# Small VectorE operations taken out of their chains, the third norm as a product with centred weights, and new written orders, in a four-layer graph network

## The chip, the cores and the metric

The kernel runs on one core of one Trainium2 chip. The metric is the time of one execution on the device in microseconds (us), lower is better. The median of three runs of the kernel before is 962.05 us (960.94 to 962.09).

## The reference, cut to what matters

Sixteen graphs of 512 nodes with 128 features pass four layers; all share one 512x512 adjacency matrix. After each layer the rows are layer-normed, with the layer's input added first.

```python
def _layernorm(x, axis=-1, eps=1e-05):
    m = jnp.mean(x, axis=axis, keepdims=True)
    v = jnp.var(x, axis=axis, keepdims=True)
    return (x - m) / jnp.sqrt(v + eps)

x = _layernorm(x + L0(x))   # L0: 5 steps of a gated recurrent unit over messages adj @ h
x = _layernorm(x + L1(x))   # L1: attention: softmax over rows of leaky(e_src_i + e_dst_j), masked by adj; elu
x = _layernorm(x + L2(x))   # L2: x W0 + (A x) W1 + (A^2 x) W2 + (A^3 x) W3, A = adj
x = _layernorm(x + L3(x))   # L3: e = p_i + q_j, normed by the mean and variance of the whole 512x512,
                            #     times adj plus adj, leaky, softmax over columns, gather, sigmoid
```

In L1 the softmax is shifted by the row's largest score; in L3 the pair scores are the sum of two columns (x @ a_i and x @ a_j), so their mean and variance come from the two columns alone.

## The kernel before, in words

A graph is four tiles (NT = 4) of 128 nodes. The work falls into two parts.

**The first part** (to about 550 us) is L0. Four graphs stand in four slots and the loops run over 4 groups of graphs, 5 steps and 4 slots; `slots(...)` interleaves the stages of neighbouring slots on each engine. Beside each slot, `beside` puts a piece of other work on VectorE: the mask in group 0 (`mask_part`), the first norm of the group before in the later ones (`norm_part`). In the last step of a group neither is done.

**The second part** is L1 to L3 for the 16 graphs. Each engine has a list of stages written out by hand as `ticks(engine, opening, steady, closing)`: an opening, one steady list that is repeated for t = 5 to 11, each entry with a lag (it does graph t - lag), and a closing. An engine does its list in that order and waits at each stage for semaphores. So graphs overlap: while TensorE gathers for one graph, VectorE scores the next but two. On the lists:

- VectorE: `scores` (row maxima of L1's scores, one operation for each of four tiles), `shifts` (five small operations), `probabilities`, `row_inverse`, `scaled_rows`, `elu_relu`, `elu_residual`, `moments_of(b, i)` and `normalise(b, i)` (norm i = 1, 2, 3 after L1, L2, L3), `pair_terms`, `pair_spread`, `pair_variance`, `column_terms`, `edge_scores`, `column_shifts`, `leaky`, `column_inverse`, `centres`, `sigmoid_residual`; `last_group` does the first norm of the last three graphs.
- TensorE: `prob_turns` and its like (transposes), `attend`, `once` (A x), `weigh` (weights w_cheb), `twice` (A^2), `pair_means`, `pair_row`, `pair_sums`, `gather`.
- ScalarE: exponentials (`line_exps`, `edge_exp`), copies out of PSUM, `normed`, `shares`, `sigmoid`, `normalise(b, 3)`.
- GpSimd: `root` and `pair_root`, a power of -1/2 for each norm, and `x2_low`.

VectorE does not order its own instructions where one reads what the one before wrote, so the kernel links them. `moments_of` has two such links (statistics of four tiles, their aggregate, variance plus epsilon), and short chains use

```python
class Chain:
    def link(self, instruction):
        self.n += 1
        instruction.then_inc(self.sem, 1)
        self.eng.wait_ge(self.sem, self.at * self.per + self.n)
```

The third norm (i = 2, after L2) reads the result of `weigh` and `twice` in PSUM and does (x - mean) * rstd in four operations of 128x128, one for each tile.

## Time and profile before

| | |
|---|---|
| median of 3 runs | 962.05 us |
| the profiled execution: its time, its span | 964.1 us, 962.3 us |
| TensorE busy | 914.2 us, 95% |
| VectorE busy | 841.6 us, 87% |
| ScalarE busy | 672.4 us, 70% |
| GpSimd busy | 100.8 us, 10% |
| mean granted TensorE clock | 0.984 of full |

Busy times of engines overlap. A busy TensorE is one with a matmul in flight: matmuls are pipelined, a record lasts from its start to a modelled end, and the next one starts before that, so the distance from start to start says what a matmul takes from the engine, and its duration does not. On VectorE too a record lasts longer than the distance to the next start. Where an instruction reads what the one before it writes, the next start comes after the end.

### The profile page before, as it was taken

What the parts mean: (1) busy time and instruction counts of PE and PEld (TensorE: products, weight loads), DVE (VectorE), ACT (ScalarE), POOL (GpSimd) and SP (SyncE); (2) the same over time, 40 slices, a digit from 0 to 9 for tenths busy, and PEclk for the clock granted to TensorE, in tenths of its full rate; (3) what the DMA queues carried; (4) which work ended last, traced back from release to release, by engine and by line L of the source; (5) the groups of instructions that cost most, each with busy time, mean ns of one, the idle gap of its engine ahead of it and who ended that gap; (6) DMA issues with size and microseconds to landing.
All of it is one profiled execution on the core that took longest, in us unless ns stands there. A gap on an engine that the chain in (4) does not pass through costs nothing.

```text
span 962.3 us, 16282 instructions
## 1 busy us (share of the span) xinstructions
PE 914.2 (95%) x5230; PEld 786.4 (82%) x5230; DVE 841.6 (87%) x2525; ACT 672.4 (70%) x1241; POOL 100.8 (10%) x100
## 2 busy tenths in 40 slices
PE   8999999999999999999999889999999999999954
PEld 6888888888888888888888568899999989998844
DVE  5888888888888888888888887999999999999883
ACT  4666666666666666666666476788888888887655
POOL 0000000000000000000000112122222221222220
PEclk9999999999999999999999999999999999999976
DMA  9000001000010000000000000000000000000000
GB/s 341 15 1 0 0 12 33 1 0 0 0 33 11 0 0 0 15 29 1 0 0 0 1 1 1 1 13 12 13 12 13 12 12 13 1 13 12 23 12 33
DMA packets 6823, 16.55 MB, mean 17 GB/s; under 512 B 752, under 2 KB 752, under 8 KB 6256
## 3 DMA queue, kind: packets, MB, share of 16 engines
q1 hardware_dynamic: 6768, 15.87, 4.6%
q8 instruction: 28, 0.46, 0.2%
q14 instruction: 27, 0.22, 0.1%
HBM read 11.67 MB, written 4.19 MB: 16 GB/s over the span
## 4 chain that ended last, share of the span: by engine, by line
PE 57%; DVE 32%; issue 4%; ACT 4%; POOL 2%; DMA 1%; SPq 0%; POOLq 0%; ACTq 0%; DVEq 0%
PE bank L374 8%; PE bank L375 8%; PE bank L377 8%; PE bank L422 6%; PE bank L424 6%; PE bank L423 6%; PE bank L367 4%; PE bank L369 4%; PE bank L382 4%; PE bank L368 4%; DVE stats L1005 4%; DVE edge L1264 4%; DVE state L1152 3%; DVE state L1175 3%; DVE edge L1249 3%
## 5 line engine op out<-in xcount | busy, mean ns | idle before, releaser
L374 PE MATMUL bank<-adjT_hi,hN 128*128 128x512 f32 x380 | 150.2, 395 | 1.0 <-issue 1.0
L375 PE MATMUL bank<-adjT_lo,hN 128*128 128x512 f32 x380 | 148.7, 391 | 0.0
L1380 POOL TENSOR_TENSOR rstd<-var_eps,minus_half 128x4 f32<-128x4 f32 x64 | 69.4, 1085 | 738.2 <-DVE var_eps L1020 700.5
L716 ACT ACTIVATE work<-bank,bias_r 128x512 f32<-128x512 f32 x80 | 55.2, 690 | 108.1 <-PE bank L424 108.1
L377 PE MATMUL bank<-adjT_hi,hN 128*128 128x512 f32 x380 | 101.9, 390 | 0.0
L374 PEld LDWEIGHTS bank<-adjT_hi,hN 128*128 128x128 f32 x380 | 72.0, 189 | 15.9 <-issue 1.3
L687 ACT ACTIVATE mT_hi<-bank 128x512 fp32r<-128x512 f32 x80 | 47.9, 599 | 52.9 <-PE bank L377 52.9
L375 PEld LDWEIGHTS bank<-adjT_lo,hN 128*128 128x128 f32 x380 | 71.9, 189 | 14.6
L377 PEld LDWEIGHTS bank<-adjT_hi,hN 128*128 128x128 f32 x380 | 71.3, 188 | 15.0
L1120 DVE TENSOR_TENSOR work<-work,state 128x512 f32<-128x512 f32 x80 | 55.4, 692 | 26.3 <-ACT work L725 26.2
L640 PE MATMUL bank<-yN,edge 128*128 128x128 f32 x480 | 60.2, 286 | 15.9 <-ACT yN L845 15.8
L640 PEld LDWEIGHTS bank<-yN,edge 128*128 128x128 f32 x480 | 57.5, 200 | 19.1 <-ACT yN L845 19.0
L422 PE MATMUL bank<-mT_hi,w_hi 128*128 128x512 f32 x160 | 69.3, 433 | 0.0
L921 DVE TENSOR_TENSOR hN<-bank,hN 128x512 fp32r<-128x512 f32 x64 | 44.3, 692 | 27.7 <-ACT hN L687 27.7
L687 ACT ACTIVATE parts<-work 128x512 fp32r<-128x512 f32 x80 | 50.7, 633 | 20.0 <-DVE work L1111 20.0
L424 PE MATMUL bank<-mT_lo,w_hi 128*128 128x512 f32 x160 | 62.9, 393 | 0.0
L921 DVE TENSOR_TENSOR parts<-work,parts 128x512 fp32r<-128x512 f32 x80 | 55.4, 692 | 8.6 <-ACT parts L687 0.9
L423 PE MATMUL bank<-mT_hi,w_lo 128*128 128x512 f32 x160 | 62.7, 392 | 0.0
L562 PE MATMUL bank<-gatN,work 128*128 128x128 f32 x480 | 60.2, 276 | 0.7 <-ACT work L687 0.7
L711 ACT ACTIVATE work<-bank,bias_z 128x512 f32<-128x512 f32 x80 | 55.2, 690 | 6.4 <-PE bank L424 2.7
L1111 DVE SCALAR_TENSOR_TENSOR work<-work,state 128x512 f32<-128x512 f32 x80 | 55.4, 692 | 4.5 <-ACT work L716 2.1
L562 PEld LDWEIGHTS bank<-gatN,work 128*128 128x128 f32 x480 | 56.8, 192 | 1.2 <-ACT work L687 0.9
(251 smaller groups left out, 2357.3 us busy)
## 6 DMA issues: line engine op xcount, KB each, us to landing
state<-x_tr SPq DMA_DIRECT2D x16, 256.0 KB, 2.8
out<-x_all SPq DMA_DIRECT2D x16, 256.0 KB, 2.0
x_all<-x_nat SPq DMA_DIRECT2D x3, 1024.0 KB, 13.8
x_all<-x_nat SPq DMA_DIRECT2D x4, 256.0 KB, 7.5
adjT<-adj_tr SPq DMA_DIRECT2D x4, 256.0 KB, 5.0
edge<-adj_nat SPq DMA_DIRECT2D x1, 1024.0 KB, 9.8
work<-temp_pack SPq DMA_DIRECT2D x1, 512.0 KB, 7.8
work<-temp_pack SPq DMA_DIRECT2D x1, 384.0 KB, 7.1
```

Source lines behind the costliest of these rows:

```text
L374: mm(psum, xN_hi[:, j, :], aT_hi[:, j, :], start=(j == 0), stop=False)
L375: mm(psum, xN_hi[:, j, :], aT_lo[:, j, :], start=False, stop=False)
L377: last = mm(psum, xN_lo[:, j, :], aT_hi[:, j, :], start=False, stop=(j == NT - 1))
L422: mm(psum, wt_hi, mv_hi, start=start, stop=False, skip_group_check=True)
L423: mm(psum, wt_lo, mv_hi, start=False, stop=False, skip_group_check=True)
L424: return mm(psum, wt_hi, mv_lo, start=False, stop=stop, skip_group_check=True)
L562: last = mm(line(b).out[:, i * D:(i + 1) * D], line(b).turned[j][:, i * P:(i + 1) * P], of_graph(gatN)[:, j, 0:D], start=(j == 0), stop=(j ...
L640: last = mm(own.pairs[:, i * D:(i + 1) * D], own.edge[j][:, i * P:(i + 1) * P], own.yN[:, j, :], start=(j == 0), stop=(j == NT - 1))
L687: return nc.scalar.activation(dst, src, ACT.Copy)
L921: return tt(dst, whole, hi.bitcast(F32), ALU.subtract)
L1111: stt(rh[:, slot.i], tr[:, slot.i], 1.0, hT[slot.s], ALU.add, ALU.mult).then_inc(rh_ready, 1)
L1380: nc.gpsimd.tensor_tensor(rstd[i][:, :], var_eps[i][:, :], minus_half[:, :], ALU.pow).then_inc(rstd_ready[i], 1)
```

## The change

It has four edits:

1. Each chain becomes several stages of their own: `shifts` becomes `row_maxima`, `row_shifts`, `shifts`; `pair_spread` becomes `pair_centre`, `pair_apart`, `pair_spread`; `column_terms` becomes `column_norms`, `column_terms`; `column_shifts` becomes `column_minima`, `column_shifts`; `moments_of` becomes `row_stats`, `row_means`, `row_spread`. Each waits for the semaphore of the one before. In `row_shifts` one scalar_tensor_tensor takes the place of `s_leak` and a maximum of two tensors.
2. The four weights of L2 have their mean over the output features taken out, once (`centre_weights`: three VectorE operations in the last step of group 0), so that x3 before its norm has mean zero and `normalise(b, 2)` is one product of two tiles at a time with a broadcast rstd.
3. `weigh(0)` waits for the centred weights, and `probabilities(b, 0)` for `row_inverse` of the graph before.
4. The lists of all four engines are new. In the steady list `attend` now has lag 3, `x2_turn` 4, `once`, `weigh` and `twice` 5, `gather` 6 (before: 2, 3, 3, 3, 4, 5).

```diff
-            def row_moments(b, i):
+            def row_means(b, i):
+
                 wait(dve, norm_chain[i], 2 * b + 1)
                 if not isinstance(b, int):
                     carry(0)
                 for t in range(NT):
                     last = nc.vector.bn_aggr(moments[i][:, t, :], stats[i][:, t, :])
                 last.then_inc(norm_chain[i], 1)
+
+            def row_spread(b, i):
+
                 wait(dve, norm_chain[i], 2 * b + 2)
...
+                if i == 2:
+                    for h, bank_of_pair in enumerate((edges(b).low, edges(b).high)):
+                        pair = slice(2 * h, 2 * h + 2)
+                        last = tt(of_graph(x3N)[:, pair, :],
+                                  bank_of_pair[:, :].rearrange("p (t k d) -> p t k d", k=2, d=D)[:, :, 1],
+                                  rstd[2][:, pair].unsqueeze(2).to_broadcast([P, 2, D]), ALU.mult)
+                    last.then_inc(norm_done[2], 1)
+                    return
...
+            def centre_weights(slot):
+
+                powers = w_cheb[:, :].rearrange("p (k d) -> p k d", d=D)
+                if slot.s == 1:
+                    dve.wait_ge(temp_read, 1)
+                    nc.vector.tensor_reduce(w_mean[:, :], powers, mybir.AxisListType.X, ALU.add).then_inc(weights_centred, 1)
+                if slot.s == 2:
+                    dve.wait_ge(weights_centred, 1)
+                    ts(w_mean[:, :], w_mean[:, :], 1.0 / D, None, ALU.mult).then_inc(weights_centred, 1)
+                if slot.s == 3:
+                    dve.wait_ge(weights_centred, 2)
+                    tt(powers, powers, w_mean[:, :].unsqueeze(2).to_broadcast([P, 4, D]),
+                       ALU.subtract).then_inc(weights_centred, 1)
...
+            def row_maxima(b):
+
+                wait(dve, scores_ready, b + 1)
+                wait(dve, projection_copied, b + 1)
+                tt(line(b).s_max[:, :], of_graph(gatN)[:, :, D], line(b).row_max[:, :], ALU.add).then_inc(maxima_ready, 1)
+
+            def row_shifts(b):
+
+                wait(dve, maxima_ready, b + 1)
+                on = line(b)
+                stt(on.shift[:, :], on.s_max[:, :], SLOPE, on.s_max[:, :], ALU.mult, ALU.max).then_inc(row_shift_ready, 1)
+
             def shifts(b):
 
+                wait(dve, row_shift_ready, b + 1)
                 on = line(b)
                 own = of_graph(gatN)[:, :, D]
-                c = Chain(dve, shift_chain, 3, b)
-                wait(dve, scores_ready, b + 1)
-                wait(dve, projection_copied, b + 1)
-                c.link(tt(on.s_max[:, :], own, on.row_max[:, :], ALU.add))
-                c.link(ts(on.s_leak[:, :], on.s_max[:, :], SLOPE, None, ALU.mult))
-                c.link(tt(on.shift[:, :], on.s_max[:, :], on.s_leak[:, :], ALU.max))
-                c.close()
                 tt(on.bias_1[:, :], own, on.shift[:, :], ALU.subtract)
```

The steady list of VectorE, before and after:

```diff
-                  ((last_group, 1, 1), (pair_terms, 4, 0), (pair_terms, 4, 1), (probabilities, 1, 0),
-                   (last_group, 1, 2), (sigmoid_residual, 5), (pair_spread, 4), (probabilities, 1, 1),
-                   (pair_variance, 4), (moments_of, 5, 3), (column_terms, 4), (last_group, 1, 3),
-                   (probabilities, 1, 2), (scaled_rows, 2), (edge_scores, 4, 0), (probabilities, 1, 3),
-                   (edge_scores, 4, 1), (last_group, 1, 4), (last_group, 2, 6), (elu_relu, 2),
-                   (edge_scores, 4, 2), (last_group, 1, 5), (elu_residual, 2), (edge_scores, 4, 3),
-                   (leaky, 4, 0), (column_shifts, 4), (leaky, 4, 1), (leaky, 4, 2), (row_inverse, 1),
-                   (last_group, 0, 0), (leaky, 4, 3), (moments_of, 2, 1), (column_inverse, 4),
-                   (centres, 5, 3), (moments_of, 3, 2), (normalise, 2, 1), (scores, 0), (normalise, 3, 2),
-                   (shifts, 0)),
+                  ((leaky, 6, 3), (scores, 2), (column_inverse, 6), (row_maxima, 2), (row_shifts, 2),
+                   (row_spread, 4, 1), (shifts, 2), (row_stats, 5, 2), (row_means, 5, 2),
+                   (row_spread, 5, 2), (normalise, 4, 1), (probabilities, 2, 0), (normalise, 5, 2),
+                   (pair_terms, 5, 0), (pair_terms, 5, 1), (probabilities, 2, 1), (sigmoid_residual, 6),
+                   (last_group, 4, 0), (pair_centre, 5), (pair_apart, 5), (scaled_rows, 3),
+                   (probabilities, 2, 2), (pair_spread, 5), (last_group, 3, 4), (last_group, 4, 2),
+                   (probabilities, 2, 3), (last_group, 4, 6), (elu_relu, 3), (pair_variance, 5),
+                   (row_stats, 6, 3), (column_norms, 5), (last_group, 4, 3), (column_terms, 5),
+                   (row_means, 6, 3), (last_group, 2, 1), (last_group, 4, 5), (elu_residual, 3),
+                   (row_spread, 6, 3), (edge_scores, 5, 0), (edge_scores, 5, 1), (row_stats, 3, 1),
+                   (centres, 6, 3), (edge_scores, 5, 2), (edge_scores, 5, 3), (leaky, 5, 0),
+                   (column_minima, 5), (row_means, 3, 1), (column_shifts, 5), (leaky, 5, 1),
+                   (row_inverse, 2), (leaky, 5, 2)),
```

The steady list of TensorE after, and two pieces of ScalarE's: the stretch that stands about `sigmoid` in its steady list, and the end of its closing list.

```diff
+                  ((pair_means, 6), (once, 5), (pair_sums, 6), (prob_turns, 3), (pair_row, 6),
+                   (x1_turn, 2), (prob_turn_2, 3), (prob_turn_3, 3), (weigh, 5), (project, 2),
+                   (attend, 3, 0), (near_row, 2), (twice, 5), (attend, 3, 1), (attend, 3, 2), (gather, 6),
+                   (attend, 3, 3), (x2_turn, 4), (adj_square, 6)),
...
+                  ((line_exps, 2, 0), (x2_high, 4), (line_exps, 2, 1), (sigmoid, 6), (line_exps, 2, 2),
...
-                   (edge_exp, 14, 3), (normalise, 13, 3), (shares, 14), (edge_exp, 15, 0),
-                   (edge_exp, 15, 1), (edge_exp, 15, 2), (edge_exp, 15, 3), (shares, 15), (adj2_rows, 14),
-                   (sigmoid, 14), (sigmoid, 15), (adj2_rows, 15), (normalise, 14, 3), (normalise, 15, 3)))
...
+                   (edge_exp, 14, 3), (shares, 14), (edge_exp, 15, 0), (edge_exp, 15, 1),
+                   (edge_exp, 15, 2), (edge_exp, 15, 3), (normalise, 13, 3), (shares, 15), (sigmoid, 14),
+                   (sigmoid, 15), (normalise, 14, 3), (normalise, 15, 3)))
```

In the opening, `probabilities(0, 2)` and `probabilities(0, 3)` now stand ahead of `scores(1)`, `prob_cols` of graph 0 ahead of `line_exps` of graph 1, and wide stages stand between `row_spread(0, 1)` and `normalise(0, 1)`, where nothing stood before. At the end of VectorE's closing list `row_stats(14, 2)` follows `column_inverse(13)` with no wait for GpSimd in front of it, and the statistics of `normalise(13, 3)` are drawn out past the edge scores of graph 15.

## Rows read from the trace of the kernel before

**Rows 1.** The page: busy time, and granted clock in 40 slices.

```profile
PE 914.2 (95%) x5230; PEld 786.4 (82%) x5230; DVE 841.6 (87%) x2525; ACT 672.4 (70%) x1241; POOL 100.8 (10%) x100
...
PEclk9999999999999999999999999999999999999976
```

**Rows 2.** Windows: length, then busy of PE, PEld, DVE, ACT, POOL, clock.

```profile
40.00:537.00 497.00, 497.00 (x2333) 410.58 (x2332) 433.03 (x794) 323.73 (x525) 12.12 (x12) 1.00 0.02 7
...
614.00:885.00 271.00, 262.91 (x1988) 246.50 (x1987) 262.89 (x1180) 233.15 (x488) 59.16 (x58) 1.00 0.03 11
...
924.00:962.30 38.30, 13.32 (x80) 12.64 (x80) 22.23 (x100) 19.99 (x46) 5.90 (x6) 0.64 0.05 21
```

**Rows 3.** Critical chain from 540 us on: start, length, what.

```profile
614.07 0.79 DVE stats L1005 x4
...
659.17 0.79 DVE stats L1005 x4
...
885.04 0.80 DVE stats L1005 x4
```

**Rows 4.** Waits from 640 to 840 us: total, times, longest.

```profile
ACT sgN L852 <- PE bank L640: 11.9, 8, 1.7
...
PE bank L640 <- ACT yN L845: 3.5, 7, 0.5
```

**Rows 5.** PE timeline: start, length, instruction, idle and releaser.

```profile
662.07 0.62 PE L522 MATMUL bank<-keep,gatN 128*128 128x128 f32 x4
663.20 3.84 PE L640 MATMUL bank<-yN,edge 128*128 128x128 f32 x32 [0.50 <-ACT yN L845]
666.79 0.48 PE L374 MATMUL bank<-adjT_hi,hN 128*128 128x512 f32 x1
```

**Rows 6.** DVE timeline of the same tick.

```profile
665.53 1.37 DVE L1046 TENSOR_SCALAR work<-bank,moments,rstd 128x128 f32<-128x128 f32 x4
666.81 0.16 DVE L1163 TENSOR_TENSOR s_max_a<-gatN,row_max_a 128x4 f32<-128x4 f32 x1
...
667.21 0.16 DVE L1165 TENSOR_TENSOR shift_a<-s_max_a,s_leak_a 128x4 f32<-128x4 f32 x1
667.40 0.16 DVE L1167 TENSOR_TENSOR bias_a<-gatN,shift_a 128x4 f32<-128x4 f32 x1
667.49 0.15 DVE L1168 SCALAR_TENSOR_TENSOR bias_s_a<-gatN,shift_a 128x4 f32<-128x4 f32 x1
...
674.06 0.68 DVE L1187 TENSOR_TENSOR rl<-bank,row_inv_a 128x512 f32<-128x512 f32 x1
674.66 0.68 DVE L1249 CUSTOM_DVE_ANT_0 edge<-scaled,adjT 128x512 f32<-128x512 f32 x1
```

**Rows 7.** DVE timeline of the opening.

```profile
577.58 1.12 DVE L1046 TENSOR_SCALAR x2N<-x2pre,moments,rstd 128x128 f32<-128x128 f32 x4 [1.12 <-POOL rstd L1380]
```

**Rows 8.** DVE timeline of the end.

```profile
916.89 0.16 DVE L1031 SCALAR_TENSOR_TENSOR centre<-moments,rstd 128x4 f32<-128x4 f32 x1 [1.12 <-POOL rstd L1380]
...
930.68 0.16 DVE L1215 TENSOR_REDUCE pq_mean_b<-bank 128x2 f32<-128x8 f32 x1
```

**Rows 9.** ACT timeline of the end.

```profile
939.91 1.63 ACT L757 ACTIVATE x_all<-x4pre,centre,rstd 128x128 f32<-128x128 f32 x4
941.45 1.27 ACT L845 ACTIVATE yN<-work,col_inv_a 128x128 f32<-128x128 f32 x4
```

**Rows 10.** PE timeline of the end.

```profile
924.09 0.36 PE L618 MATMUL bank<-pq_cols_a,mean_of 128*128 128x8 f32 x2 [0.78 <-ACT sgN L852]
...
942.77 6.58 PE L640 MATMUL bank<-yN,edge 128*128 128x128 f32 x32 [10.88 <-ACT yN L845]
949.19 3.74 PE L640 MATMUL bank<-work,state 128*128 128x128 f32 x32
```

**Rows 11.** DVE timeline in the last step of group 0.

```profile
143.93 0.69 DVE L921 TENSOR_TENSOR hN<-x_all,hN 128x512 fp32r<-128x512 f32 x1
145.28 0.69 DVE L1120 TENSOR_TENSOR work<-work,state 128x512 f32<-128x512 f32 x1 [0.67 <-ACT work L725]
```

More of the change, by code:

```diff
@@ L269, in ticks @@
                 run(stage, b, args)
-        LINE_SMALL = "row_max s_max s_leak shift bias_1 bias_s row_sum row_inv"
+        LINE_SMALL = "row_max s_max shift bias_1 bias_s row_sum row_inv"
         EDGE_SMALL = "col_max col_neg col_shift c_norm c_one pq_mean pq_squares e_var e_rstd col_sum col_inv"
@@ L1021, in row_moments @@
                 done.then_inc(var_ready[i], 1)
+            def row_moments(b, i):
+                row_means(b, i)
+                row_spread(b, i)
             def moments_of(b, i):
@@ L1083, in beside @@
                     normalise(B - S, 0)
+                if slot.last and isinstance(slot.group, int) and slot.group == 0:
+                    centre_weights(slot)
                 if not slot.last and not isinstance(slot.step, int):
@@ L1173, in probabilities @@
                 wait(dve, exps_ready, b * NT + t + 1)
+                if t == 0:
+                    wait(dve, row_inv_ready, line_held(b))
                 own = line(b)
@@ L1236, in pair_terms, with column_norms @@
                     last.then_inc(pq_cols_ready, 1)
-            def column_terms(b):
-                c = Chain(dve, columns_chain, 1, b)
-                wait(dve, pair_rstd_ready, b + 1)
-                wait(dve, pq_cols_ready, b + 1)
-                c.link(ts(edges(b).c_norm[:, :], edges(b).pq_dev[:, :, 1], edges(b).pq_mean[:, 0:1], edges(b).e_rstd[:, :], ALU.subtract, ALU.mult))
-                c.close()
+            def column_norms(b):
+                wait(dve, pair_rstd_ready, b + 1)
+                own = edges(b)
+                ts(own.c_norm[:, :], own.pq_dev[:, :, 1], own.pq_mean[:, 0:1], own.e_rstd[:, :], ALU.subtract,
+                   ALU.mult).then_inc(column_norm_ready, 1)
+            def column_terms(b):
+                wait(dve, column_norm_ready, b + 1)
                 ts(edges(b).c_one[:, :], edges(b).c_norm[:, :], 1.0, None, ALU.add).then_inc(columns_ready, 1)
```

439 lines of the change are left out of this document (237 added, 202 removed).

## Prediction

> **What bounds the kernel now.** I read the page first. TensorE is busy for 95% of the span and VectorE for 87%, and TensorE's granted clock is full except in the last two slices of 40 [rows 1]. An average over parts that differ says little, so I cut the span by windows. In the first part TensorE is busy for all of its 497 us and VectorE for 433 [rows 2]: TensorE sets that part. Between 614 and 885 us both stand at 263 of 271 us [rows 2], and there the views must say which of the two waits for the other. The chain of waits answers: from 614 to 885 us it runs almost wholly over VectorE, and passes the statistics of the norm after L1 at 614.07 and, twelve graphs on, at 885.04 [rows 3]. So one graph (a tick) takes (885.04 - 614.07) / 12 = 22.58 us, and VectorE sets it. VectorE's own timeline of a tick has next to no wait in it.
>
> How far is TensorE from it? In its timeline of the same tick only one wait is seen, ahead of `gather`. The 32 records of `gather` start over 666.79 - 663.20 = 3.59 us, so a record takes 0.112 us from the engine; the four transposes before it, from 662.07 on, need 0.45 us, and `gather` starts at 663.20: the gap is 0.68 us [rows 5]. The list of waits has this one 7 times in 200 us, 3.5 us together [rows 4], and the window's unused 8.1 us over 12 ticks are 0.67 each [rows 2]. So TensorE needs about 22.58 - 0.7 = 21.9 us a tick. That number caps what a faster VectorE can bring here.
>
> **What the change takes off VectorE.** A small operation that reads what the one before wrote starts about 0.20 us after it (666.81 to 667.21 are two such steps, 667.21 to 667.40 a third); one that reads older data starts 0.09 us after (667.40 to 667.49) [rows 6]. A link thus costs 0.20 - 0.09 = 0.11 us. I counted in the steady list the places where a stage stands right behind the one that it reads. Before there are 13: three in `shifts`, two in `pair_spread`, one each in `column_terms` and `column_shifts`, six in the three norms. After there are 6 (`row_shifts`, `row_means` and `row_spread` of norm 2, `pair_terms` behind `normalise(5, 2)`, `pair_apart`, `column_terms`), and two more with only one small operation between, of which I count 0.04 us each. That is 7 x 0.11 - 2 x 0.04 = 0.69 us. The operation `s_leak` itself goes: 0.09 us.
>
> The third norm takes 666.81 - 665.53 = 1.28 us in four operations [rows 6]. Its two successors of 128x256 are in no row. A product of the same kind, PSUM times a broadcast column, takes 0.60 us from start to start for 512 elements (674.06 to 674.66), and an old 128-element operation 0.32 [rows 6]. Bounds for 256 elements are half of the first, 0.30, and midway by length between the two, 0.41; I take 0.34, near the first, as it is the same instruction and source. So 2 x 0.34 = 0.68 against 1.28: 0.60 us less (0.46 to 0.68).
>
> Together 0.69 + 0.09 + 0.60 = 1.38 us a tick (1.2 to 1.5), which puts VectorE's tick at 22.58 - 1.38 = 21.2 us. That is under TensorE's 21.9. **The bound moves to TensorE**, and of 1.38 us only 0.7 can show. Two engines at 97 and 100% of a tick with lists in fixed order will still make each other wait at times: I take 22.0 us a tick, a gain of 0.58, over 12 ticks 7.0 us (at the floor 8.2; with a gain of 0.2 each, 2.4). ScalarE has room: 233 of 271 us [rows 2].
>
> A rule of the Trainium skill speaks against this. The rows just given say that a link costs 0.11 us. "VectorE: DVE Perf Modes", section "The DRAIN you can't avoid", says that every VectorE operation is followed by a flush of the pipe whether or not a semaphore stands between, that "the semaphore costs nothing extra here", and so that one should cut the number of operations and not the waits. By that rule the 0.69 us would not be there. By that rule, the trace disagrees.
>
> **Opening, 537 to 614 us.** `normalise(0, 1)` waits 1.12 us for GpSimd's power, right behind its variance, and that of graph 1 likewise [rows 7]; after, `scores(2)` or a stage like it stands between. Graph 0's exponentials, its products and its transposes go ahead of graph 1's. Both sit on the chain of the first graph. Against it stands that `adj_square(1)` now runs between `attend(0)` and the transposes of graph 1, 8 records of 512 columns. Bounds: nothing, and 2 x 1.12 plus some 2 us of reordering, 4.2; I take 2.0.
>
> **Between 885 and 924 us** TensorE has one wait of the same kind left, so 0.5 us.
>
> **End, 924 to 962 us.** TensorE is all but idle, at a clock of 0.64 [rows 2]. It has waited 10.88 us when `gather(14)` starts, and this takes 949.19 - 942.77 = 6.42 us where the same 32 records took 3.59 at full clock [rows 5, 10]: it runs at the lower of the clock's two levels, 1.2 GHz, after the idle time. That penalty stays, since the idle time stays. What leads to 942.77 gets shorter in two ways. ScalarE does `normalise(13, 3)` ahead of `shares(14)`, 941.45 - 939.91 = 1.54 us [rows 9]; after, it stands behind the exponentials of graph 15, where `gather(14)` covers it. If that cover went, the 1.54 us would be back, but `gather(15)` waits for `gather(14)` at least as long. Second, VectorE: `normalise(15, 2)` is 0.6 us shorter, and the statistics of norm 3 of graph 13 leave the stretch before `pair_centre(15)` at 930.68 [rows 8] in part (two links and two small stages, 0.6 us), and `pair_variance(14)` moves ahead. I count 1.5 us of it. And the wait of 1.12 us for GpSimd that now stands ahead of `row_stats(14, 2)` at 916.89 [rows 8] goes, but TensorE's `gather(13)` and the ScalarE operation behind it, which end at 924.09 [rows 10], come later, so it brings nothing by itself. Sum 3.0 us; bounds 1.5 (the ScalarE move alone) and 4.5.
>
> **Added work.** `centre_weights` puts one reduction, one small operation and one product over 128x512 in slots of the last step of group 0. VectorE waits 0.67 us for ScalarE in each such slot, just where they stand [rows 11], and a 512-element operation takes 0.60 from start to start [rows 6]. Cost nothing; uncovered it would be 1.4 us once. The new waits of `weigh(0)` and of `probabilities(b, 0)` are for things done long before (`row_inverse` stands three stages ahead of the next tick): nothing. No transfer is moved; stores follow the last norm as before.
>
> **Sum.** 7.0 + 2.0 + 0.5 + 3.0 = 12.5 us. From the profiled execution's own time, 964.1 (span 962.3), that is 951.6; this execution lies 2.05 us above the median of the runs, so the forecast for the median is 962.05 - 12.5 = 949.5 us. Its own range, from the bounds: gains of 8.2 + 4.2 + 0.5 + 4.5 = 17.4 and 2.4 + 0 + 0.5 + 1.5 = 4.4 do not all meet; 945 to 953.5.
>
> **Rivals.**
>
> *The new lists keep a gap on TensorE.* The old list has its gap of 0.7 us at one place that VectorE's pace put there; a new list can have another, say at `pair_means` or `prob_turns`. For it speaks that two full engines leave no slack; against it that every hand-over now has a tick more lag for `once` and `gather`. At 22.4 us a tick the 12 ticks bring 2.2 us, and the sum is 2.2 + 2.0 + 0.5 + 3.0 = 7.7: 954.4 us (952 to 957.5).
>
> *Links cost nothing by themselves.* Then VectorE saves 0.09 + 0.60 = 0.69 us and needs 21.9, the same as TensorE. Both at one load give me 22.3 us a tick, 3.4 us in all, and 1 us less in the opening and the end: 962.05 - (3.4 + 1.5 + 0.5 + 2.5) = 954.2 us. This is the rule of the Trainium skill's page "VectorE: DVE Perf Modes" told above. The 0.20 against 0.09 us in one and the same chain speaks against it.
>
> *The norm does not get cheaper.* If the two products cost 1.28 us as before, VectorE needs 21.8 and TensorE still 21.9. The steady part hardly moves: about 951 us. I give it little, and its time lies in the forecast's range.
>
> *Slower: `sigmoid` comes too late for `pair_means`.* `pair_means` of the next graph waits for the tanh of the last, since both use one PSUM bank. Before, `once` stands between `gather` and `pair_means`; after, only `attend(3, 3)` and `x2_turn`, 8 + 4 records of 0.112 us = 1.35 us, in which the 0.6 us tanh must run. ScalarE was there early before: it waited for `gather` 8 times, 11.9 us, at most 1.7 [rows 4]. After, `sigmoid` stands behind a pair of exponentials that wait for `shifts` on VectorE. While it is late everything behind `pair_means` on TensorE is late: `once`, the transposes, `weigh`. If ScalarE comes to it x us late, TensorE loses x - 0.6 a tick. Slower than before is reached when the tick grows by more than 5.5 / 12 = 0.46 us over 22.58, so at 23.05, at x = 1.8 us. With x = 2.3 the tick is 23.6: 12 x 1.0 lost, 5.5 gained, 968.5 us.
>
> **Chances.** Forecast (with the norm that is not cheaper) 0.57; a gap kept 0.21; links free 0.08; slower 0.12, and 0.02 for a tick so near 23 us that it cannot be told from before. From 952.5 to 957.5 lie the second and third, so the range 944 to 957.5 leaves out the slower side and a little on both ends, 0.2 in all. About 0.2% (1.9 us) is what can be told from no change: faster 0.85, same 0.03, slower 0.12.
>
> **What would show it.** The statistics after L1 recur every 21.9 to 22.1 us and not 22.58; VectorE's waits grow from near nothing to 0.6 us or more a tick, and the chain of waits runs over TensorE. Third norm: two records that start 0.34 us apart. Small operations with a wide one between start 0.09 us after what stands before them. At the end, `gather(14)` starts 3 us sooner counted from 924.09's instruction, still at the lower clock. Wrong would be a chain that still runs over VectorE at 22 us or more (the savings mis-sized), a wait of TensorE's ahead of `pair_means` (the slower rival), or a first part that ends later than before (`centre_weights` uncovered).

## The result and the profile after

The kernel after takes 956.14 us (median of 5 runs, 954.68 to 957.48), the kernel before 962.05 in the same session (5 runs, 960.9 to 962.5): a ratio of 0.9935, 95% interval 0.9924 to 0.9947. I had forecast 949.5. The gain is 5.9 us where I counted 12.5. The profiled execution of after took 957.48 us, with a span of 955.7; that of before has 962.3.

The page of after, busy time by engine and the granted clock, as in [rows 1]:

```profile
PE 913.8 (96%) x5230; PEld 787.1 (82%) x5230; DVE 832.7 (87%) x2480; ACT 670.9 (70%) x1241; POOL 104.0 (11%) x100
...
PEclk9999999999999999999999999999999999999986
```

Windows of after, those of [rows 2] and then the second cut in two (length, busy of PE, PEld, DVE, ACT, POOL, clock, DMA share, GB/s):

```profile
40.00:537.00 497.00, 497.00 (x2333) 410.62 (x2332) 434.20 (x797) 323.71 (x525) 12.11 (x12) 1.00 0.02 7
614.00:885.00 271.00, 265.32 (x2019) 250.25 (x2018) 259.64 (x1153) 234.74 (x495) 64.31 (x59) 1.00 0.03 11
...
614.00:753.00 139.00, 138.68 (x1072) 132.33 (x1071) 136.07 (x611) 124.29 (x267) 33.62 (x31) 1.00 0.03 12
753.00:885.00 132.00, 126.64 (x949) 117.92 (x948) 123.58 (x545) 110.45 (x228) 30.69 (x28) 1.00 0.03 10
```

The same two windows of before:

```profile
614.00:753.00 139.00, 135.99 (x1039) 128.49 (x1037) 136.19 (x623) 121.50 (x258) 30.99 (x32) 1.00 0.03 11
753.00:885.00 132.00, 126.93 (x950) 118.02 (x950) 126.70 (x559) 111.65 (x231) 28.17 (x27) 1.00 0.03 11
```

The first part did not move, so `centre_weights` is free: VectorE has 1.2 us more of work there, TensorE none. TensorE's idle time went from 3.0 to 0.3 us up to 753 us, and from 5.1 to 5.4 behind it. The steady list repeats only for t = 5 to 11. Where it ends, the gain per graph ends too.

To say where the time went I count from `project(0)`, which starts at 551.25 us in both profiled executions (in the experiments between 549.2 and 551.5), and take the starts of `gather`:

| stretch | before | after | gained | forecast |
|---|---|---|---|---|
| `project(0)` to `gather(0)` | 66.74 | 69.75 | -3.0 | +2.0 |
| `gather(0)` to `gather(6)` | 135.61 | 132.03 | +3.6 | +7.5 with the next row |
| `gather(6)` to `gather(13)` | 165.97 | 163.66 | +2.3 | (in the row above) |
| `gather(13)` to the end | 42.73 | 39.01 | +3.7 | +3.0 |

The steady tick is 22.00 us, as forecast. By these stretches the opening is what is most wrong: 5.0 us of the 5.9 by which I missed the profiled gain of 6.6. But the stretches do not hold the same work. Ahead of `gather(0)` TensorE has 396 matmul records in before and 412 in after, and between `gather(6)` and `gather(13)` 1184 and 1168: the new lists do 16 records of `attend` earlier, since in a tick three of its four `attend` pieces now stand ahead of `gather` and not one. At 0.112 us each these are 1.8 us (an estimate). Counted with the same work the opening loses 1.2 us and not 3.0, and the stretch from `gather(6)` to `gather(13)` gains 0.5 and not 2.3.

**The opening.** TensorE's timeline of after, with the idle time ahead of an instruction and its releaser:

```profile
600.13 0.63 PE L383 MATMUL bank<-keep,x2N 128*128 128x128 f32 x4 [1.35 <-DVE work L1062]
602.42 0.39 PE L621 MATMUL bank<-pq_cols_a,mean_of 128*128 128x8 f32 x2 [1.67 <-DVE pq_cols_a L1288]
```

Ahead of these, VectorE and GpSimd:

```profile
588.45 0.69 DVE L1254 SCALAR_TENSOR_TENSOR x2pre<-ex,x2pre 128x512 f32<-128x512 f32 x1 [2.89 <-ACT ex L796]
...
600.02 0.85 DVE L1288 CUSTOM_DVE_ANT_0 product<-work,a_i_row 128x128 f32<-128x128 f32 x1
...
599.45 1.27 POOL L1485 TENSOR_TENSOR hN<-x2N,hN 128x512 fp32r<-128x512 f32 x1 [0.64 <-ACT hN L691]
```

and windows of 5 us behind them, of after:

```profile
600.00:605.00 5.00, 3.20 (x14) 2.54 (x15) 4.95 (x26) 3.81 (x7) 0.72 (x1) 0.87 0.00 0
605.00:610.00 5.00, 5.00 (x33) 4.51 (x32) 2.34 (x8) 3.06 (x6) 0.55 (x1) 0.79 0.00 2
```

and of before:

```profile
600.00:605.00 5.00, 4.58 (x39) 4.27 (x39) 4.86 (x28) 3.64 (x6) 0.70 (x1) 1.00 0.00 0
605.00:610.00 5.00, 5.00 (x32) 4.52 (x31) 4.22 (x15) 3.70 (x6) 0.93 (x1) 1.00 0.01 2
```

The chain of graph 0 did come forward, but graph 1 was pushed back for it: its norm after L1 starts at 597.59 against 592.89. On ScalarE `elu_exp(1)` stands behind all `prob_cols(2)`, hence VectorE's wait of 2.89 us. TensorE waits 3.0 us in two places. The second wait is for `pair_terms(0)`, whose first operation, at 600.02, lasts 0.85 us instead of its usual 0.28 while GpSimd's `x2_low` runs. Behind the waits TensorE's granted clock is 0.87 and 0.79: part of those ten microseconds ran at the lower level, 1.2 GHz. Worked out from these two windows, that costs 5 x 0.13 + 5 x 0.21 = 1.7 us of its work. In before the clock stays at 1.00.

**The steady tick.** VectorE's timeline of after:

```profile
665.96 0.68 DVE L1221 SCALAR_TENSOR_TENSOR state<-work 128x512 f32<-128x512 f32 x1
666.57 0.75 DVE L1062 TENSOR_TENSOR work<-bank,rstd 128x256 f32<-128x256 f32 x2
667.36 0.86 DVE L1288 CUSTOM_DVE_ANT_0 product<-work,a_i_row 128x128 f32<-128x128 f32 x1
668.15 0.08 DVE L1288 DVE_READ_ACCUMULATOR2_ANT pq_cols_a<- 128x1 f32 x1
668.15 0.28 DVE L1288 CUSTOM_DVE_ANT_0 product<-work,a_i_row 128x128 f32<-128x128 f32 x1
...
684.69 0.16 DVE L1198 TENSOR_TENSOR s_max_a<-gatN,row_max_a 128x4 f32<-128x4 f32 x1
684.89 0.16 DVE L1204 SCALAR_TENSOR_TENSOR shift_a<-s_max_a 128x4 f32<-128x4 f32 x1
684.97 0.16 DVE L1029 TENSOR_SCALAR var_eps<-moments 128x4 f32<-128x4 f32 x1
```

and GpSimd's:

```profile
666.79 1.28 POOL L1485 TENSOR_TENSOR hN<-x2N,hN 128x512 fp32r<-128x512 f32 x1 [0.65 <-ACT hN L691]
```

The new norm takes the VectorE slot from 666.57 to about 667.3, the 2 x 0.34 that I had counted, and a small operation that reads old data starts 0.08 us after the one before it, a linked one 0.20: both as forecast against [rows 6]. But the first of eight equal `pair_terms` operations lasts 0.86 us instead of 0.28, and it ends, at 668.22, 0.15 us after GpSimd's `x2_low` (666.79 + 1.28 = 668.07). VectorE is held up for 0.58 us, about what the norm had saved. Set against the usual duration of the same operation, the VectorE operations that overlap an `x2_low` show twelve such hold-ups in after, 9.2 us together: one in the opening, one in each of six steady ticks and five in the closing (5.2 us). (The expectations below count ten and 7.1 us; two of the closing, at 795.06 and 840.64, are missing there.) Before has four, 2.4 us, none of them in its steady stretch. The chain of waits of after has this hold-up as a piece of its own, in the place of the VectorE chain of [rows 3]:

```profile
639.92 1.47 PE bank L609 x13
641.48 0.90 DVE stats L1010 x4
...
644.65 0.68 DVE work L1062 x2
645.35 0.08 DVE product L1288
645.43 0.71 issue
646.14 0.08 DVE pq_cols_a L1288
...
650.53 0.62 DVE state L1221 x2
651.20 1.09 PE bank L539 x8
```

So the tick of 22.00 us is not TensorE's own need, which I took it for: it is a loop from `twice` over the norm, `pair_terms` and `probabilities` on VectorE back to `prob_turns` on TensorE.

**The end.** TensorE's timeline of after, as in [rows 10]:

```profile
921.21 0.36 PE L621 MATMUL bank<-pq_cols_a,mean_of 128*128 128x8 f32 x2 [0.78 <-ACT sgN L856]
...
936.41 6.32 PE L643 MATMUL bank<-yN,edge 128*128 128x128 f32 x32 [9.46 <-ACT yN L849]
942.57 3.74 PE L643 MATMUL bank<-work,state 128*128 128x128 f32 x32
```

and ScalarE's, as in [rows 9]:

```profile
939.10 1.63 ACT L761 ACTIVATE x_all<-x4pre,centre,rstd 128x128 f32<-128x128 f32 x4
940.63 1.26 ACT L849 ACTIVATE work<-work,col_inv_b 128x128 f32<-128x128 f32 x4
```

From the `pair_means` of graph 14 to `gather(14)` it is 15.20 us, before 18.68: 3.5 us less, still at the lower clock (942.57 - 936.41 = 6.16 us). `normalise(13,3)` at 939.10 now lies under `gather(14)`, as forecast.

### The profile page after: what moved, and what is told of

It is laid out like the page before. It is cut to its first block, busy times and chain, and to the rows that moved or that the text cites. A ratio compares the mean times of both kernels' runs of the same rounds, so it can differ in the third digit from the quotient of the medians.

```text
span 955.7 us, 16235 instructions
## 1 busy us (share of the span) xinstructions
PE 913.8 (96%) x5230; PEld 787.1 (82%) x5230; DVE 832.7 (87%) x2480; ACT 670.9 (70%) x1241; POOL 104.0 (11%) x100
## 4 chain that ended last, share of the span: by engine, by line
PE 74%; DVE 16%; ACT 4%; issue 4%; POOL 1%; DMA 1%; SPq 0%; POOLq 0%; ACTq 0%; DVEq 0%
PE bank L375 8%; PE bank L378 8%; PE bank L376 8%; PE bank L423 6%; PE bank L425 6%; PE bank L424 6%; PE bank L383 4%; PE bank L609 4%; PE bank L368 4%; PE bank L370 4%; PE bank L369 4%; PE bank L643 2%; PE bank L595 2%; PE bank L597 2%; PE bank L539 2%
## 5 line engine op out<-in xcount | busy, mean ns | idle before, releaser
L1474 POOL TENSOR_TENSOR rstd<-var_eps,minus_half 128x4 f32<-128x4 f32 x64 | 73.3, 1147 | 742.6 <-DVE var_eps L1029 701.1
L1162 DVE SCALAR_TENSOR_TENSOR work<-work 128x512 f32<-128x512 f32 x80 | 55.4, 692 | 2.7
```

Source lines behind the costliest of these rows:

```text
L1474: nc.gpsimd.tensor_tensor(rstd[i][:, :], var_eps[i][:, :], minus_half[:, :], ALU.pow).then_inc(rstd_ready[i], 1)
```

## The experiments

Each was run 4 to 12 times beside the kernel before on one chip. Ratios are to before, so 0.9935 is where the kernel after stands. "Relative" times count from `project(0)`. They stand in the order of the questions.

**1. What is each part of the change worth?** The third norm put back, weights not centred, all lists kept:

```diff
-                if i == 2:
-                    for h, bank_of_pair in enumerate((edges(b).low, edges(b).high)):
...
-                    centre_weights(slot)
```

> The changed kernel, but the third norm again as four subtract-and-multiply operations, weights not centred. My theory: VectorE has 0.8 us of slack a tick beside TensorE's 22.0, the old norm takes 0.53 us of it (1.28 instead of 0.75 us), so the steady tick stays at 22.0 to 22.1 us and the whole at 956 to 957.5 us (changed kernel: 956.1). Rival, the product is what brought the gain: the tick goes to 22.5 us and the whole to 962 us.

Measured 961.67 us, ratio 0.9985 (0.9974 to 0.9995), steady tick 22.04. The tick was right and the whole was not: the new stages and lists together are worth 1.4 us, the product norm 4.8. Little of that lies in the tick, where the hold-up eats it: 3.0 us lie in the closing (`gather(6)` to `gather(13)` takes 166.7 us against 163.7), 0.9 in the opening, 0.6 in the six ticks. The other way round, before with the product norm alone:

```diff
+                if i == 2:
+                    for h, bank_of_pair in enumerate((edges(b).low, edges(b).high)):
...
+                    pe.wait_ge(weights_centred, 3)
```

> The kernel before with the old lists and chains, and only the third norm as a product with centred weights. VectorE sets the tick there. My theory: it needs 0.53 us less, so the tick goes from 22.58 to 22.05 us, 12 ticks bring 6.4 us, the end 0.5: 955 us, as good as the whole change. Rival, the gain needs the new lists (TensorE's gap stays where the old list puts it): 960 to 962 us.

Measured 957.84 us, 0.9947 (0.9934 to 0.9961): one edit in the old lists gives nearly all of the change's gain. But the steady tick is 22.52 and not 22.05. From its start to the next operation the norm takes 0.66 us here and 1.28 in before, so the product takes 0.6 us off VectorE (the 0.53 of the expectation set a duration against a distance between starts). No operation is held up in this kernel's steady stretch, and still the tick moved by only 0.06, so VectorE did not set the old tick alone. The chain of waits of this kernel runs from `project` over ScalarE's copies `gatN` and `yN` to `gather`, and TensorE's timeline has the old gap in front of it:

```profile
662.15 3.84 PE L643 MATMUL bank<-yN,edge 128*128 128x128 f32 x32 [0.50 <-ACT yN L848]
```

**2. Was the gap ahead of `gather` a second bound?** `attend(2,1)` moved to fill it, with the product norm and without:

```diff
-                  ((twice, 4), (prob_turn_3, 2), (project, 1), (attend, 2, 0), (near_row, 1), (gather, 5),
-                   (once, 3), (pair_means, 4), (x2_turn, 3), (attend, 2, 1), (pair_sums, 4), (pair_row, 4),
+                  ((twice, 4), (prob_turn_3, 2), (project, 1), (attend, 2, 0), (near_row, 1), (attend, 2, 1), (gather, 5),
+                   (once, 3), (pair_means, 4), (x2_turn, 3), (pair_sums, 4), (pair_row, 4),
```

> The kernel before with the product norm, and in TensorE's steady list attend(2,1) moved from behind x2_turn to ahead of gather, so that 0.9 us of work lies where TensorE waited 0.5 to 0.7 us for yN. My theory: with the product norm the old tick (22.52) is held by a loop of project, ScalarE's copies gatN, its shares and gather; with the gap filled TensorE has no wait, and the tick is 21.9 to 22.1, over some 7 ticks 3 us off 957.8: about 954.8. Rival: gather, and so sigmoid and pair_means of the next graph, only come later by as much, VectorE waits, and the tick stays at 22.4 or more, near 958.

> The kernel before with only that move of attend(2,1), the old norm in four operations kept. If VectorE too needs the old tick, as my prediction read it, filling TensorE's gap brings nothing or next to nothing: 22.5 to 22.6 us a tick, about 963. Rival: VectorE had slack all along and only the loop over ScalarE held the tick; then it falls to 22.0 to 22.2 and the whole to about 959.5.

With the product 956.28 us, 0.9933 (0.992 to 0.9945), tick 22.38; without it 962.28, 0.9999 (0.999 to 1.0008), tick 22.57. With the old norm, filling TensorE's gap brings nothing: the wait moves to `pair_sums` (0.55 us), and in its steady ticks the chain of waits runs over VectorE alone. So VectorE needs the old tick as well: with both edits the tick gives way by 0.20 us, 0.14 of them by the filled gap, and a new wait of 0.39 us for `pq_dev` ahead of `pair_sums` takes the rest. Both loops were within 0.1 us of the old tick (22.52 and 22.57), so that shortening one alone shows the other.

**3. Do the links cost?** In e4 and e5 the chains of VectorE's steady list are closed up (14 links a tick), with the old norm and with the product:

```diff
-                   (last_group, 4, 0), (pair_centre, 5), (pair_apart, 5), (scaled_rows, 3),
-                   (probabilities, 2, 2), (pair_spread, 5), (last_group, 3, 4), (last_group, 4, 2),
...
-                   (column_minima, 5), (row_means, 3, 1), (column_shifts, 5), (leaky, 5, 1),
+                   (pair_centre, 5), (pair_apart, 5), (pair_spread, 5), (probabilities, 2, 3),
...
+                   (leaky, 5, 0), (column_minima, 5), (column_shifts, 5), (leaky, 5, 1),
```

> The kernel of e1 (old norm), and in VectorE's steady list every chain stands closed up again: 14 links a tick instead of 6. My theory: a link costs 0.11 us, so VectorE needs 21.8 + 0.8 = 22.6 us a tick and is the bound again: tick 22.5 to 22.7 us over the seven steady ticks, 3 to 4.5 us more than e1. Rival, a link costs nothing by itself (the flush comes anyway): tick and time as e1 within 0.5 us.

> The kernel after, with the chains of VectorE's steady list closed up again (each small stage right behind the one that it reads, 14 links a tick), and the product norm kept. With the old norm the same edit took the tick from 22.04 to 23.28 us. If the links are work for VectorE and VectorE sets that tick, the 0.6 us that the product norm saves come off it: about 22.7 us a tick, 4 us over the kernel after, some 960.5. Rival: the product's saving is lost in the tick because the operation behind it is held up while GpSimd works; then the tick stays at 23.2 and the whole is near 963. Second rival, links cost nothing: 22.0 and 956.

e4: 967.86 us, 1.0048 (1.0033 to 1.0064), tick 23.28, which is 1.24 over e1's. e5: 962.57 us, 0.9992 (0.9981 to 1.0003), tick 23.02. A tick grows by 1.0 to 1.2 us when the chains are closed, with the same operations. The closed lists also move the stages a little, so this is links and order together. VectorE's timeline of e4 has one wait a tick that e1 lacks:

```profile
657.47 0.69 DVE L1296 CUSTOM_DVE_ANT_0 edge<-scaled,adjT 128x512 f32<-128x512 f32 x1 [0.30 <-ACT scaled L833]
```

The eight links at 0.11 us are 0.9 us (an estimate), and 0.3 us are this wait: together 1.2. That speaks against "links cost nothing", as do the 0.20 and 0.08 us side by side in the list of after. The Trainium skill's page "VectorE: DVE Perf Modes", section "The DRAIN you can't avoid", says that the semaphore costs nothing extra; here the trace disagrees with it. Of the forecast's two sizes for e5 it is the rival's that nearly holds: the product saves 0.26 us of the tick and not 0.6. In e5 the first `pair_terms` operation of a steady tick lasts 0.65 us, a hold-up of 0.36, which takes most of the rest.

**4. The opening.** Before's openings in front of after's lists:

```diff
-                   (attend, 1, 0), (attend, 1, 1), (attend, 1, 2), (attend, 1, 3), (x2_turn, 0)),
...
+                   (twice, 0), (once, 1), (attend, 2, 1), (attend, 2, 2), (attend, 2, 3), (x2_turn, 1),
+                   (pair_means, 0), (pair_row, 0), (x1_turn, 4), (pair_sums, 0), (weigh, 1),
+                   (prob_turns, 3), (prob_turn_2, 3)),
```

> The changed kernel with the opening lists of the kernel before (its chains written as the new stages), steady and closing lists new. My theory: the new opening is what lost the gain: the norm after L1 of graph 1 comes 4.7 us later than before and gather of graph 0 3.0 us later. With the old opening gather(0) starts at 616 to 618.5 us instead of 621.0 and the whole takes 952 to 954 us. Rival, the new steady list needs its own opening and the loss comes from its depth: gather(0) at 621 us again, 956 us.

962.65 us, 1.0003 (0.9992 to 1.0014): `gather(0)` at 71.65 relative and then a tick of 27.12 at the seam. An opening is fitted to its steady list. Then graph 1's norm brought forward, with `once(1)` ahead of `pair_means(0)`:

```diff
-                   (u_cols, 0), (prob_cols, 2, 0), (prob_cols, 2, 1), (prob_cols, 2, 2), (adj2_rows, 2),
-                   (prob_cols, 2, 3), (adj2_rows, 3), (adj2_rows, 4), (x1_cols, 3), (elu_exp, 1),
+                   (u_cols, 0), (prob_cols, 2, 0), (prob_cols, 2, 1), (elu_exp, 1), (prob_cols, 2, 2), (adj2_rows, 2),
...
+                   (attend, 2, 2), (attend, 2, 3), (x2_turn, 1), (once, 1)),
```

> The kernel after, with graph 1's norm after L2's attention layer brought forward in the opening: ScalarE's elu_exp(1) goes ahead of the last two copies of graph 2's probabilities, row_spread(1,1) and normalise(1,1) go ahead of scores(3) on VectorE, x2_high(1) and x2_low(1) come forward with them, and TensorE does once(1) ahead of pair_means(0). My theory: the kernel after loses 3.0 us on before up to the first gather because TensorE waits 1.35 us for x2_turn(1) and 1.67 us for pair_means(0), so gather(0) comes at about 618.0 instead of 621.0, the steady tick stays at 22.00, and the whole is near 953.1. Rival: pair_means(0) is bound by VectorE's scores(3) and pair_terms, so the wait only moves behind once(1), or another comes (adj_square, prob_turns(3)); then gather(0) at 620 to 621 and 955 to 956.

955.68 us, 0.9923 (0.9909 to 0.9937), `gather(0)` at 70.18: no gain that can be told from after. The expectation's rival held: TensorE now waits 1.28 us ahead of `x2_turn(1)` and 1.79 ahead of `pair_sums(0)`, and the clock falls to 0.66 in one window of 5 us. Next, idle matmuls in the two waits of after:

```diff
+            def filler(n):
+                for _ in range(n):
+                    mm(C0[:, D:2 * D], ident[:, :], w_ext[:, 0:D], start=True, stop=True)
```

> The kernel after, with idle matmuls in the opening: TensorE does 12 products of constants ahead of x2_turn(1) and 15 behind it (0.112 us each, into unused columns of a PSUM bank), in the two stretches in which it waits 1.35 and 1.67 us in the kernel after. Nothing that the others wait for comes earlier by it. My theory: of the 3.0 us that the opening loses, some 1.7 come from TensorE's clock, which falls after these waits (granted 0.87 and 0.79 in the two stretches of 5 us from 600 us on, 1.00 in before). Filled, the clock stays at 1.00 and gather(0) comes 1.7 us sooner counted from project(0), 68.1 us instead of 69.75; the whole is about 1.7 us faster than the kernel after. Rival: the clock falls all the same or the fill delays x2_turn(1); then 69.8 or later.

957.27 us, 0.9945 (0.9931 to 0.9959), `gather(0)` at 70.75. One half of the theory held: the clock is 1.00 in each window of 5 us from 590 to 615 us. The other half this run does not show, since one such product is two records; the fills took 2.7 and 3.4 us instead of 1.35 and 1.67. The 3.0 us too many, less 1.7 for the clock, would be 1.3 us later; it came 1.0 later. So it is shown that the clock holds when the waits are filled, and the 1.7 us stay worked out from the windows. Last, real work in both waits: graph 1's norm forward as above, and on TensorE

```diff
-                   (attend, 1, 0), (attend, 1, 1), (attend, 1, 2), (attend, 1, 3), (x2_turn, 0)),
+                   (attend, 1, 0), (attend, 1, 1), (attend, 1, 2), (attend, 1, 3), (x2_turn, 0), (once, 0),
...
+                   (attend, 2, 2), (attend, 2, 3), (once, 1), (x2_turn, 1), (pair_means, 0),
+                   (pair_row, 0), (pair_sums, 0)),
```

> The kernel after with its opening laid out so that TensorE has work in its waits: the norm of graph 1 comes forward as in the run with the repaired opening, and TensorE does once(1) ahead of x2_turn(1) (which waits for normalise(0,2), as they share a PSUM bank), then pair_means(0), pair_row(0) and pair_sums(0). x2_low(1) on GpSimd then runs beside scores(3), and pair_terms of graph 0 is not held up. In the kernel after, TensorE waits 1.35 and 1.67 us there, VectorE is held 0.57 us, and the clock costs 1.7 us. Expected: gather(0) at 67 to 68.5 us after project(0) instead of 69.75, steady tick 22.00, the whole 954 to 955. Rival: the wait only moves to pair_sums(0), the clock falls there, and nothing changes, as before.

953.45 us, 0.9908 (0.9894 to 0.9923), `gather(0)` at 66.83, 2.9 us sooner than in after and as early as in before, with after's 412 records ahead of it and not 396; the rest is unchanged (tick 22.00). Its windows of the same 10 us:

```profile
600.00:605.00 5.00, 3.43 (x24) 2.80 (x23) 4.89 (x27) 2.83 (x6) 0.00 (x0) 1.00 0.00 0
605.00:610.00 5.00, 5.00 (x32) 4.38 (x31) 4.07 (x14) 4.90 (x9) 0.55 (x1) 1.00 0.01 2
```

One wait of 1.34 us is left, in place of two, and the clock holds. `x2_turn(1)` waits for `normalise(0,2)`, as they share a bank; `once(1)` does not, and fits in front of it.

**5. Why does the gain stop with the steady list?** The steady lists for one tick more:

```diff
-        STEADY, CLOSING = 5, 12
+        STEADY, CLOSING = 5, 13
```

> The kernel after, with the steady lists run for one tick more (t = 5 to 12), the closing lists skipping what has been begun. In the kernel after TensorE is idle 0.3 us of 139 in the steady stretch and 5.4 of 132 in the closing up to 885 us, so if it is the written closing that keeps the gain back, one tick more should give about 0.9 us: 955.2. Rival: the closing lists are fitted to one another from t = 12 on, and the seam shifted by a tick opens a gap of its own of 1 us or more: 957 or later.

963.88 us, 1.0006 (0.9995 to 1.0016): `gather(6)` to `gather(7)` takes 35.44 us instead of 26.88. That is the expectation's rival, larger than I put it: the closing lists do not take a further tick. What holds the closing back is not shown by this; part of it are the five hold-ups there (question 6). And ScalarE's move at the end undone:

```diff
-                   (edge_exp, 15, 2), (edge_exp, 15, 3), (normalise, 13, 3), (shares, 15), (sigmoid, 14),
+                   (edge_exp, 14, 3), (normalise, 13, 3), (shares, 14), (edge_exp, 15, 0), (edge_exp, 15, 1),
```

> The kernel after, with ScalarE's normalise(13,3) put back ahead of shares(14). My prediction counted 1.54 us for its move behind the exponentials of graph 15: gather(14) should start 1.5 us later than 936.4 and the whole be 957.6. Rival: ScalarE has slack there, or the stretch waits for VectorE, and nothing changes (956.1).

959.38 us, 0.997 (0.9959 to 0.9981), 3.4 us slower than after, with `gather(14)` 4.6 us later. I had counted 1.54 for the operation and left out its wait, as ScalarE's timeline of this kernel shows:

```profile
936.17 1.65 ACT L761 ACTIVATE x_all<-x4pre,centre,rstd 128x128 f32<-128x128 f32 x4 [3.31 <-DVE centre L1045]
```

VectorE now does the statistics of graph 13 late, past the edge scores of graph 15. Its list and ScalarE's move only work together.

**6. The hold-up behind GpSimd.** `x2_low` cut to one tile of four:

```diff
-                nc.gpsimd.tensor_tensor(own.x2_lo, own.x2N[:, :, :], own.x2_hi.bitcast(F32),
+                nc.gpsimd.tensor_tensor(own.x2_lo[:, 0:1, :], own.x2N[:, 0:1, :], own.x2_hi[:, 0:1, :].bitcast(F32),
                     ALU.subtract).then_inc(x2_lo_ready, 1)
```

> The kernel after, with GpSimd's x2_low cut to a quarter of its columns (the low part of x2 is not computed for three of four tiles). In a steady tick of the kernel after the first pair_terms operation lasts 0.86 us instead of 0.28, and ends where x2_low on GpSimd ends. If GpSimd holds it up, it falls back to 0.28 us with the shorter x2_low, the tick stays at 22.00 since TensorE sets it, and the whole gains at most 1 us. Rival: it is held by its link to the product norm; then it stays at 0.86.

948.73 us, 0.986 (0.984 to 0.9881): not the 1 us at most that I expected but over 7. `pair_terms` is back to 0.29 us, the tick is 21.79, `gather(0)` comes at 67.61 with the clock at 1.00, and `gather(6)` to `gather(13)` takes 159.76 us against 163.66. In its steady ticks TensorE has no wait left, so 21.79 us is what TensorE needs here. Hold-ups or the chain (a shorter `x2_low` also lets `once` start sooner)? The same quarter with idle work behind it:

```diff
+                nc.gpsimd.tensor_tensor(unused[:, :], adjT[:, 0, 0:3 * D], adjT[:, 1, 0:3 * D], ALU.subtract)
```

> As x2_low cut to a quarter (three tiles of the low part are not computed), but behind the quarter GpSimd does an idle subtraction of 128x384 constants into unused memory, so that the semaphore comes as early as in that kernel while GpSimd is busy for as long as in the kernel after, or a little longer. If VectorE's hold-ups cost the 8 us, they are back: pair_terms 0.86 us or more, 956 to 957. Rival: the earlier semaphore brought them (once and weigh start sooner); then 949 to 950.

957.47 us, 0.9943 (0.9927 to 0.9959). All of the gain is gone though the semaphore comes as early. GpSimd's timeline of it:

```profile
667.13 0.46 POOL L1486 TENSOR_TENSOR hN<-x2N,hN 128x128 fp32r<-128x128 f32 x1 [0.65 <-ACT hN L692]
667.54 1.00 POOL L1488 TENSOR_TENSOR unused<-adjT 128x384 f32<-128x384 f32 x1
```

and VectorE's:

```profile
667.69 1.00 DVE L1289 CUSTOM_DVE_ANT_0 product<-work,a_i_row 128x128 f32<-128x128 f32 x1
```

The tick is 22.14 with a hold-up of 0.72 us, 22.00 with 0.58, 21.79 with none. In the opening, too, the waits (1.35 and 1.80 us), the lower clock (0.89 and 0.77) and `gather(0)` at 69.91 are back. And in before, with the same quarter:

> The kernel before, with x2_low cut to a quarter (three tiles of the low part are not computed). In before, VectorE is held up by GpSimd in 4 places, 2.45 us together, none of them in the steady stretch; in after in 10 places, 7.12 us, one in each steady tick. If the hold-ups are what the change lost, this gains little here: 1 to 3 us, 960 to 962, steady tick still 22.5 or more. Rival: a shorter x2_low is worth as much in before (a chain that both kernels have): 955.

959.84 us, 0.9976 (0.9966 to 0.9985): 2.3 us, tick still 22.58. So the change brought on most of this cost: it set two things side by side that had stood apart. With the old norm in the new lists (question 1) `x2_low` ran beside four operations that read PSUM and held up nobody in the steady stretch; in the closing the five hold-ups are there as well, so those come with the new lists and not with the product. A remedy that keeps the whole computation is to let VectorE do `x2_low`:

```diff
+            def x2_low(b):
+                wait(dve, x2_hi_ready, b + 1)
+                own = edges(b)
+                tt(own.x2_lo, own.x2N[:, :, :], own.x2_hi.bitcast(F32), ALU.subtract).then_inc(x2_lo_ready, 1)
```

> The kernel after, with the whole x2_low (all four tiles) done by VectorE instead of GpSimd: in the steady list behind normalise(b,2), elsewhere where the trace of after shows hN just ready. VectorE pays some 0.6 us for it and GpSimd no longer holds it up (0.58 us a steady tick, 7.1 us in ten places in all). If the hold-ups and the length of x2_low in the chain norm, high part, low part, once are what costs, the steady tick is 21.8 to 22.0, the opening 1 to 2 us shorter and the closing 1 to 3 us: 952 to 954.5. Rival: VectorE's extra 0.6 us in each graph is as dear as the hold-ups, and the whole is 956 to 958.

955.48 us, 0.9928 (0.9914 to 0.9943), tick 21.91: VectorE pays 0.6 us of its own for 0.58 of waiting, and the whole cannot be told from after. With the better opening:

> Both whole-computation edits together: x2_low on VectorE and the opening of the run before this one. If both are worth what their traces say they add up: steady tick 21.91, gather(0) at 67 to 68.5 us after project(0), 953 to 954, faster than both kernels. Rival: the opening is set by something else and the whole stays at 955.5.

953.81 us, 0.9905 (0.989 to 0.9919), tick 21.91, `gather(0)` at 66.91. The same as the better opening alone. The best version with the whole computation is thus after with that opening, 953.45 us, faster than both kernels.

## Why the prediction was wrong, step by step

- *First part and `centre_weights`*: right. TensorE busy 497.00 of 497 us in both.
- *Norm as a product*, 2 x 0.34 us: right as a duration (0.66 in the old list). That it takes 0.60 us off VectorE's tick was wrong in this list. Right behind it comes an operation with two SBUF inputs while GpSimd works, and 0.58 us go back. I priced the operation and not what it uncovers.
- *Links*, 0.11 us each: the durations hold (0.20 and 0.08), and closing the chains costs 1.0 to 1.2 us a tick in the new list: 8 x 0.11 and a new wait of 0.3 for ScalarE.
- *VectorE sets the old tick*: half right. A saving of 0.6 us on VectorE brought 0.06, and filling TensorE's gap alone nothing; both loops held it, and the gap that I put down to VectorE's pace was in part a loop of its own.
- *The new tick, 22.0 us*: the number was right to 0.01, its reason was not. That it comes so close is luck. TensorE needs 21.79 (I read 21.9) and the rest is the hold-up.
- *12 ticks of it*: wrong. I counted 12 at 0.58, 7.0 us. Six ticks brought 3.6 us; from `gather(6)` on the written closing decides and brought 2.3, of which 1.8 are the `attend` records done earlier, with TensorE as idle as before.
- *Opening, +2.0 us*: this term failed even in its sign. My bounds were nothing and 4.2 us of gain, and `gather(0)` came 3.0 us later; 1.8 of these are work done earlier, and 1.2 us are lost. I followed graph 0 and not graph 1, whose chain pays for it; I saw no hold-up of `pair_terms(0)`; and I took no fall of the clock into account. The better opening brought `gather(0)` 2.9 us forward with the same work, and the shorter `x2_low` in the order of after 2.1 us. In both the clock stays at 1.00. So order and hold-up share the cause, as each of these two remedies by itself keeps the clock up.
- *End, 3.0 us*: right in sum (3.7 in the profiled span). In its terms the ScalarE move was under-priced: 1.54 counted, 3.4 measured when undone.
- *`sigmoid` late for `pair_means`*: did not happen; `pair_means` has no wait in the steady stretch.

5.9 us were missing. By the stretches of the table they are 5.0 in the opening and 1.6 in the ticks, less 0.7 gained at the end; with the same work in each stretch 3.2 in the opening and 3.4 in the ticks, less the same 0.7. The steps that failed are these two terms of the sum, 2.0 for the opening and 7.0 for 12 ticks.

The 956.14 us lie within the whole range, 944 to 957.5, and near the 954.4 of the rival with a kept gap on TensorE. It was not that rival's mechanism: it has a tick of 22.4 us with a wait on TensorE, and the tick is 22.00 without one.

## What to carry to other kernels

Where two engines share a tick, take the slack of each loop, not of each engine: remove one and another can stand right behind it, here at 0.06 us. When an operation gets shorter, look at what slides into its time, and beside what on the other engines. A gain per tick holds only while the steady list repeats; price opening and closing for the graph that is pushed back, too.

## What the runs showed of the hardware

- A VectorE operation with two SBUF inputs that starts while GpSimd reads SBUF is held until about GpSimd's end: 0.86 instead of 0.28 us beside a 1.28 us operation, 1.00 beside the longer GpSimd work of the kernel with idle work on GpSimd (0.46 and 1.00 us). Operations that read PSUM (the norm at 666.57, the scores) ran on, and so did statistics with one SBUF input: four in 0.86 us, as usual, from 897.39 us on in after, while an `x2_low` ran from 896.70 to 897.97. The Trainium skill's page "SBUF — State Buffer", section "SBUF: two separate sides", says that the two engines share one pair of ports as an exclusive lock for a whole instruction, and that a VectorE operation with two SBUF inputs, or in a mode that uses two ports, contends for it. The trace agrees, and the rule would have changed my sum. I did not weigh it.
- Small operations can be held as well: at 868.14 us in after a 128x4 one with two SBUF inputs (`s_max`) took 1.20 us instead of 0.16, and at 886.34 us one with a single SBUF input (`col_neg`) 1.11 instead of 0.16. Why this one and not the statistics, no run here tells.
- TensorE's clock falls after two waits that lie close together: 1.35 and 1.67 us (0.87 and 0.79 granted in the next two windows of 5 us), 1.35 and 1.58 in the kernel with `x2_low` on VectorE (0.67 and 0.98), 1.28 and 1.79 in the first repaired opening (1.00 and 0.66). It stays at 1.00 after 1.34 and 1.10 (the quarter of `x2_low`), with one wait of 1.34 us, and with the waits filled. What exactly decides it these runs do not settle.
